# One product of the token projection moves from GpSimd to VectorE, and the store order changes

**Profile.** One profiled execution on the slowest core, in us unless ns is written; L12 is line 12 of the kernel. 1 busy time (PEld: TensorE's weight loads), 2 busy tenths in 40 slices (PEclk: granted clock), 3 DMA queues, 4 the chain that ended last, 5 costly groups with the idle time before them and its releaser, 6 DMA issues. The chain is left out here.

```text
span 3069.5 us, 123916 instructions
## 1 busy us (share of the span) xinstructions
PE 2184.8 (71%) x49504; PEld 1536.0 (50%) x49504; DVE 2526.3 (82%) x10178; ACT 1508.2 (49%) x5241; POOL 738.3 (24%) x938
## 2 busy tenths in 40 slices
PE   1000000288888859999999999999999999947889
PEld 0000000165556546666666666666666666623389
DVE  6999999867767758888888888888888888869966
ACT  5100200055555546666666666666666666535455
POOL 0000000077778731111111111111111111145400
PEclk9555555599999965555555555555555555577889
DMA  4000000133333332222222222222222222143212
GB/s 174 0 0 0 0 0 0 56 110 134 141 132 140 133 98 49 48 48 48 45 48 48 49 46 47 46 48 49 48 46 46 48 48 49 35 150 122 72 74 103
DMA packets 380296, 197.80 MB, mean 64 GB/s; under 512 B 260288, under 2 KB 349640, under 8 KB 378568
## 3 DMA queue, kind: packets, MB, share of 16 engines
q1 hardware_dynamic: 378488, 189.41, 22.2%
q10 hardware_dynamic: 1232, 0.46, 0.1%
HBM read 98.21 MB, written 91.52 MB: 62 GB/s over the span
## 5 line engine op out<-in xcount | busy, mean ns | idle before, releaser
L1099 ACT ACTIVATE scan_sc_root<-scan_st 128x1 f32<-128x1 f32 x784 | 159.0, 203 | 520.2 <-DVE scan_st L1304 520.2
L1031 POOL TENSOR_TENSOR scan_lhs<-scan_raw_sb,scan_pair_mask 128x128 f32<-128x128 f32 x392 | 172.8, 462 | 972.5 <-ACT scan_raw_sb L1074 972.5
L1157 PE MATMUL scan_zbar_ps<-scan_grad_sum,constants 32*32 32x128 f32 x1568 | 358.5, 406 | 0.0
L753 PE MATMUL ps_qk<-constants,proj_w_nat 128*128 128x128 f32 x8 | 2.2, 435 | 498.2 <-DMA proj_g_column<-in_ttt_w_dram 498.2
L1184 PE MATMUL scan_w_ps<-scan_grad,scan_lhs_scaled 32*64 32x32 f32 x6264 | 341.8, 300 | 0.0
L1178 PE MATMUL scan_z_ps<-scan_grad,scan_lhs_scaled 32*32 32x32 f32 x6264 | 258.2, 246 | 99.8 <-DVE scan_grad L1321 85.8
L460 DVE SCALAR_TENSOR_TENSOR pool<-pool,limits 128x12768 f32<-128x12768 f32 (+2 forms) x24 | 322.1, 13422 | 2.4 <-POOL pool L398 1.6
L1109 ACT ACTIVATE scan_lhs_scaled<-scan_lhs,scan_sc_rq 128x128 f32<-128x128 f32 x784 | 315.1, 402 | 8.9 <-DVE scan_sc_rq L1309 2.0
L1302 DVE CUSTOM_DVE_ANT_0 scan_sc_y<-scan_z_ps,scan_g_lr 128x32 f32<-128x32 f32 x784 | 149.6, 191 | 155.6 <-PE scan_z_ps L1178 144.4
L1173 PEld LDWEIGHTS scan_zbar_ps<-scan_w_state,scan_kq_blocks 64*32 64x32 f32 x6272 | 154.7, 137 | 237.2 <-issue 224.5
L1184 PEld LDWEIGHTS scan_w_ps<-scan_grad,scan_lhs_scaled 32*64 32x64 f32 x6264 | 237.1, 199 | 50.0
(11 more groups left out here) (298 smaller groups left out, 5731.6 us busy)
## 6 DMA issues: line engine op xcount, KB each, us to landing
dram_scan_rows<-proj_row SPq DMA_DIRECT2D x98, 272.0 KB, 2.1
scan_rows<-dram_scan_rows SPq DMA_DIRECT2D x784, 34.0 KB, 2.1
dram_kq_features<-proj_kqT SPq DMA_DIRECT2D x98, 256.0 KB, 2.3
scan_kq_compact<-dram_kq_features SPq DMA_DIRECT2D x196, 128.0 KB, 2.5
image<-in_x_dram SPq DMA_DIRECT2D x8, 1568.0 KB, 20.3
dram_q_tokens<-proj_qk_rotated SPq DMA_DIRECT2D x98, 128.0 KB, 2.1
dram_scan_outputs<-scan_zbar SPq DMA_DIRECT2D x784, 16.0 KB, 1.6
fin_z<-dram_scan_outputs SPq DMA_DIRECT2D x14, 896.0 KB, 5.0
```

The costliest lines, as they stand in the source:

```text
L1157: last = nc.tensor.matmul(zb_ps[half][rows_of(r), 0:HALF * HD], k.pair_ones[rows_of(r)], gsum[rows_of(r), at:at + HALF, :].rearrange("p n ...
```

**Starting point.**

| what | value |
|---|---|
| time, median of 3 runs | 3072.05 us (3068.62 to 3075.06) |
| the profiled execution: time, span | 3071.32 us, 3069.5 us |
| busy in the span: PE, DVE, ACT, POOL | 2184.8, 2526.3, 1508.2, 738.3 us |
| first and last start of POOL's `cosines` (L685) | 621.1 us, 1099.0 us |

**Task.**

```python
xn = _ln(xf, ln_w, ln_b, EPS_OUT)
XQ = _rope(heads(xn @ q_w.T), L)
XK = _rope(heads(xn @ k_w.T), L)
XV = heads(xn @ v_w.T)
ttt_lr = jax.nn.sigmoid(jnp.einsum('bnkc,hdc->bhnkd', Xc, lr_w) + lr_b.reshape(1, NH, 1, 1, 1))
...
def step(carry, inp):          # the scan, which runs after the projection
    W1c, b1c = carry
    xq, xk, xv, et = inp
    Z1 = xk @ W1c + b1c
    grad = _ln_l2_bwd(Z1, xv - xk, g, bb)
    ...
```

**Change tried.** The product that makes the target is taken out of POOL's list and put into VectorE's, between the stages that scale the queries and keys and the values and rates. A wait of `less_values` on the product two tiles back goes with it. SyncE stores queries (lag 3), rows (lag 5), features (lag 3) where it stored rows (lag 5), queries (lag 4), features (lag 4).

```diff
@@ sync
-                in_step([(5, store_rows), (4, store_q), (4, store_features)], TILES)
+                in_step([(3, store_q), (5, store_rows), (3, store_features)], TILES)
@@ gpsimd
-                def target(s, p, h):
-                    pool.wait_ge(uc_ready, s + 1)
-                    pool.wait_ge(lr_ready, s + 1)
-                    nc.gpsimd.tensor_tensor(row[:, s % 3, :, HD:2 * HD], heads(u1[:, p, :]),
-                                            row[:, s % 3, :, 2 * HD:2 * HD + 1].broadcast_to([P, HEADS, HD]),
-                                            ALU.mult).then_inc(row_ready, 1)
-
-                in_step([(2, deviation), (3, rotate), (5, target), (2, cosines)], TILES)
+                in_step([(2, deviation), (3, rotate), (2, cosines)], TILES)
@@ vector
                 def less_values(s, p, h):
                     dve.wait_ge(gk_done, s + 1)
-                    reused(dve, row_ready, s)
                     nc.vector.tensor_tensor(u1[:, p, :], pu[p][:, 0:C], vt[:, s % 3, 0:C], ALU.subtract).then_inc(uc_ready, 1)
+
+                def target(s, p, h):
+                    dve.wait_ge(uc_ready, s + 1)
+                    dve.wait_ge(lr_ready, s + 1)
+                    nc.vector.tensor_tensor(row[:, s % 3, :, HD:2 * HD], heads(u1[:, p, :]),
+                                            row[:, s % 3, :, 2 * HD:2 * HD + 1].broadcast_to([P, HEADS, HD]),
+                                            ALU.mult).then_inc(row_ready, 1)
...
-                in_step([(5, less_values), (2, keys_queries), (2, values_rates), (2, first_halves), (2, second_halves),
+                in_step([(5, less_values), (2, keys_queries), (5, target), (2, values_rates), (2, first_halves), (2, second_halves),
                          (1, mean), (1, variance)], TILES)
```

**Effect.** New time over old: 0.9765, so faster.

The time fell from 3072.05 to 2999.36 us (median of 3 runs, 2997.06 to 3002.88), a ratio of 0.9765 with a 95% interval of 0.9743 to 0.9788. The profiled execution took 3002.88 us with a span of 3001.1 us, against 3071.32 and 3069.5 us before.

A forecast was written before the change was run, and what follows sets the result against it. VectorE's ring was to bound the projection: 3.54 busy plus 0.55 power plus 0.41 to 0.85 product less 0.4 hidden, taken as 4.45 us. (4.91 - 4.45) x 97 = 45 us off 3072 gives 3027 us, range 3005 to 3056.

The forecast's parts named there:

- The main cause of the gain: Projection: rotation, product, row store, then queries' store landing about 2.1 us after issue set the 4.91 us a tile; new order breaks this.
- the trace names an ACT instruction as releaser: Rotation's wait in the projection: the queries' store landing fits it, and the ACT copy was long done.
- VectorE's ring: Projection after the change: variance, POOL's power, keys and queries, target, values, halves, mean is tightest, 4.1 to 4.5 us, taken 4.45.
- 3.54 us a tile: VectorE's busy time per projection tile before the change, used as the base of its new ring.
- 0.4 us that hides: Some 0.4 us of less_values on VectorE, hidden behind POOL's power and subtracted from the ring.
- less POOL work: Projection: with it the two half rotations should shorten, offsetting part of the product; no size given.
- PE's 4.22 us a tile: PE's busy time per projection tile of 20 matmuls, set beside VectorE's ring of 4.1 to 4.5 us.
- POOL's relief by 0.7 us a tile: POOL's work per projection tile falls by about 0.7 us to 3.2 us.
- The danger named on the other side: VectorE's ops beside POOL run near 1.5 us, product included; period about 5.05 us, 3086 us; slower by over 0.2%: 0.07.

**Why the prediction missed.**

The prediction was 3027 us with a range of 3005 to 3056 us; 2999.36 us were measured. The direction was right, the size was not: it forecast 45 us of gain and 72.7 us came. In what follows the rotation is POOL's sum that ends the rotation of a tile's queries and keys, the half rotations are the two products with the sines that VectorE makes for it, the product is the one that makes the target, and a ring is a closed chain of waits whose length is the time per tile.

**The main cause of the gain, rightly named.** In the kernel before, a tile's rotation on GpSimd (POOL) waited until the queries of two tiles back had landed in DRAM, and SyncE issued that store only after the rows' store, which waits for the product behind the rotation. Rotation, product, issue and some 2.1 us of landing made a ring of 4.93 us a tile in the mean, 4.8 us in the median. The trace shows the wait directly: 93 of the 96 rotations that have such a landing before them started 0.21 us after it. The change issues the queries' store right after the rotation, a tile earlier; no rotation then started sooner than 3.1 us after the landing. With the store order changed alone the kernel took 2968.5 us; with only a third buffer for the rotated queries and keys, neither part of the change, it took 2970.8 us. Both ran at 3.94 us a tile. That the trace names an ACT instruction as releaser of the rotation, and that this is not it, was read correctly: the wait for ACT's copy stood untouched in the run with the third buffer.

The Trainium skill, DMA: Bandwidth & Descriptors, section "Anatomy of one DMA — SWDGE (gpsimd) path", has a fixed cost of about 2.0 us for each transfer, most of it the receipt of the last write, for transfers issued from GpSimd. The stores here are issued from SyncE and took 2.1 us in the median from issue to landing before and 1.7 us after, data included, which is near that size; none is issued from GpSimd, so the figure itself is not tested.

**The step that failed: the size of VectorE's ring.** The prediction summed VectorE's new ring as its busy time of before (3.54 us a tile), plus 0.55 us for the power, plus 0.41 to 0.85 us for the product, less 0.4 us that hides, and took 4.45 us near the upper end with handovers. The period after is 4.21 us. This difference is (4.45 - 4.21) x 97 = 23 us of the 27.6 us by which the time was missed; the rest is the period before, 4.93 and not 4.91 us, and what the medians moved outside the stage. The mis-sized term is the 3.54 us: it held the half rotations at what they cost in the kernel before. The prediction said that they should shorten and priced it at nothing. These are their rows over the whole stage, before and after (busy us, mean ns of one, idle before):

```profile
L876 DVE TENSOR_TENSOR proj_rope_b<-proj_qk,proj_rope 128x256 f32<-128x256 f32 x196 | 177.3, 944 | 0.0
```

```profile
L875 DVE TENSOR_TENSOR proj_rope_b<-proj_qk,proj_rope 128x256 f32<-128x256 f32 x196 | 140.8, 757 | 0.0
```

They went from 177.3 / 98 = 1.81 us a tile to 140.8 / 98 = 1.44 us, 0.37 us less. The other terms took part of it back. With the product at the 0.81 us and the hidden operation at the 0.42 us that were measured, the sum is 3.54 - 0.37 + 0.55 + 0.81 - 0.42 = 4.11 us, and some 0.1 us of handovers is left to 4.21 us.

That POOL's operations lengthen the half rotations is shown by a run: a needless product of 0.79 us a tile put at the end of POOL's list of the changed kernel, tied to nothing, took them from 1.42 back to 1.84 us in the periods read and the kernel from 2999.4 to 3036.3 us. The prediction gave less POOL work as the reason for them to shorten, and that is not the measure. With the store order changed alone POOL was busy without a gap, and they took 118.5 / 98 = 1.21 us a tile, less than in the changed kernel. What counts is which POOL operation each half meets and how much of it is left: before, mostly the rotation near its start and then the product; in the changed kernel the cosines and then an idle POOL; with the store order alone the last 0.14 us of the rotation and then the product.

**The ring on VectorE is the right limit of the changed kernel.** It runs from the variance over POOL's power, keys and queries, product, values, half rotations and mean to the next variance, and its steps sum to 4.21 us, the period. With the product computed for one of 32 columns the period fell to 4.03 us and the time to 2979.3 us, by what product and halves together gave back.

**PE's 4.22 us a tile, given as a bound beside it, was not a bound.** With the store order alone the same matmuls ran at 3.94 us a tile, and PE's busy sum shrank with them, to 80.00 us for 404 of them. A sum of overlapping, modelled matmul times is not the time that PE needs.

**The second part of the change costs time beside the first.** The prediction counted POOL's relief by 0.7 us a tile and never priced the store order without the product's move. Against the store order alone the whole change costs 30.9 us (2999.4 against 2968.5 us), or some 27 us by the ratios to the kernel before timed with each: 4.21 - 3.94 = 0.27 us over 97 steps, 26 us, in this stage. The scan behind it took 1555.5 us from its first to its last statistics in the changed kernel and 1548.1 us in the other, with 1554.0 us in the kernel before; no run isolates those 7 us. With the product on VectorE, POOL rests 1.02 us a tile while VectorE's ring stays closed; with the product on POOL, POOL's list of 3.94 us is full and VectorE waits some 1.0 us a tile for the power. The move gains only where the old store order stays: alone it took 3011.5 us, 4.31 us a tile. It shortens the ring through the store by taking the product from behind the rotation, but does not open it: 90 of 96 rotations still started 0.21 us after the landing.

**The danger named on the other side did not come.** The prediction's other case was a product that costs its worst, 1.5 us, in the ring. It cost 0.81 us. (By the prediction's own terms that case comes to 3.54 + 0.55 + 1.5 - 0.4 = 5.19 us a tile, and not to about 5.05 us as it said.) In 96 of 98 tiles it began 0.53 to 1.03 us before the end of the same rotation, 0.53 us in the median.

**What to carry to other kernels.**

- When a wait is put down to an instruction that was long done, check every wait in front of the instruction that waited, and ask which landing fits. A landing that precedes the start by the same small time in nearly every tile is the one (here 0.21 us), and one more buffer, with nothing else changed, settles it.
- Issue the store that frees a buffer as soon as its data are ready, and keep it from standing in an in-order queue behind a store that waits for something later.
- A change of two parts may gain by one and lose by the other: run each alone.
- When two engines hinder each other and one's list changes, lay the other engine's operations anew beside it. In these kernels each of them cost what was left of the operation that it met plus some 0.28 us, and 0.41 us where it met none; a mean or a median of before (0.85 us) is no price for that.

**What the runs showed of the hardware.**

**An operation of VectorE with two operands in SBUF that begins inside a POOL operation ends only after it.** In the kernel after, the product of 256 elements a partition ended 0.28 us after the rotation in each of the 96 tiles in which it began inside it. The first half rotation, of the same size, ended 0.28 us after the cosines that it began in, and in the run with the needless product the second half ended 0.28 us after that product. The product of 8 elements a partition ended 0.03 us after the rotation. The only exceptions in the stage are four half rotations of the kernel before, told below. So what comes after POOL's end goes with the size of the operation, and the time before it is a wait; with POOL idle, a half takes 0.41 us. The Trainium skill, SBUF — State Buffer, section "Who interferes with whom", states it as an exclusive lock on a port pair that both engines use: a VectorE instruction with two SBUF inputs contends with a GpSimd instruction that reads SBUF, and the order of issue decides which one blocks. These traces agree.

**An operation with one operand in PSUM is not lengthened.** The scaling of keys and queries reads PSUM and one SBUF tensor and ran beside the rotation in 97 of 98 tiles of the kernel after:

```profile
L862 DVE SCALAR_TENSOR_TENSOR proj_qk<-ps_qk,proj_rstd,proj_proj_bias x98: 750/751/752, 620.2 to 1028.2; 128x512 f32<-128x512 f32 x98
```

Its spread is 2 ns over all 98 tiles, where the half rotations before went from 410 to 1507 ns. Closer still is the subtraction of the values, the same kind of operation as a half rotation and of the same size, but with one operand in PSUM. In the kernel before it ran wholly inside the cosines in 71 of 98 tiles, and it never took over 426 ns:

```profile
L852 DVE TENSOR_TENSOR proj_u<-ps_u,proj_vt x98: 416/419/426, 630.9 to 1106.1; 128x256 f32<-128x256 f32 x98
```

The same section of the Trainium skill has a VectorE instruction with at most one SBUF input free of the lock outside of the 2-port modes, and both rows agree.

**POOL's operations are lengthened as well.** The cosines, which start while the product is running, took 1458 ns in the median behind the full product and 1275 ns behind the one of 8 elements a partition. In four tiles of the kernel before a half rotation began in the first 0.03 us of the rotation. It took 415 to 417 ns, as with POOL idle, and the rotation took 1544 to 1565 ns instead of its median of 1265 ns.

**What limits the kernel with the store order alone at 3.94 us a tile** was tested by no run. The trace speaks for POOL's list: its four operations follow each other without a gap, and POOL waits for nothing from 650 to 950 us. PE's row, which is modelled, is at 80.00 of 80 us too, but so it is in the run with the product for one of 32 columns, at 4.03 us a tile.
